# Edge and scan stage: VectorE weighs the gathered rows behind the product that reads the last state

### What is the reference?

```python
# edges: for each edge a score per head, and weighted rows summed by target
e     = leaky_relu(s_src[src] + s_tgt[tgt], 0.2)
exp_e = exp(e - max(e))
denom = segment_sum(exp_e, tgt)
agg   = segment_sum(proj[src] * attn[:, :, None], tgt)

# scan over the nodes (in order of degree), 16 states for each of 256 channels
dA  = exp(dt[:, :, None] * A)
dBx = (dt * xc)[:, :, None] * Bm[:, None, :]
h   = dA_t * h + dBx_t          # step
y_t = h @ C_t
...
```

### Which lines change?

In the odd states `weigh` moves behind `read`; the two semaphore increments that stood between them (`da_f`, `bb_f`) now come ahead of `weigh`. The even states are issued in the order of before.

```diff
                     dbx_at = ch.n
-                    if q:
-                        weigh(g)
-                    else:
+                    if not q:
                         at = leaky(g, at)
                     if n or not first:
                         if n:
                             ch.after(scanned)
                             dve.sem_inc(da_f, 1)
                         ch.after(dbx_at)
                         dve.sem_inc(bb_f, 1)
                         read((n - 1) % NS, first)
                     else:
                         ch.after(dbx_at)
                         dve.sem_inc(bb_f, 1)
-                    if q == 0:
+                    if q:
+                        weigh(g)
+                    else:
                         exponents(g, at)
```

### What does the profiler show before the change?

How to read it: one execution, slowest core, us unless ns; L and a number is a source line. 1 busy time by engine, 2 the same in 40 slices (tenths; PEclk the granted TensorE clock), 3 DMA queues, 4 the chain that set the end, 5 groups by cost and what they waited for, 6 DMA issues and landing times. The chain is left out here.

```text
span 3449.6 us, 37804 instructions
## 1 busy us (share of the span) xinstructions
PE 2432.4 (71%) x10077; PEld 1592.3 (46%) x10077; DVE 2290.0 (66%) x3286; ACT 1434.8 (42%) x3338; POOL 1828.8 (53%) x1607
## 2 busy tenths in 40 slices
PE   7884067637888888888888846878850399999532
PEld 6732033214444444444444424656640288888310
DVE  7786278859999999999999947887840000000366
ACT  2394055635656666566656523343320022222100
POOL 6486622257777777777777735454207411111463
PEclk8898588869999999999999977888965699999655
DMA  5352433366667766666666752232132466666543
GB/s 175 134 207 31 167 111 124 125 197 191 196 189 198 202 196 193 196 195 191 199 198 192 199 128 65 79 106 73 48 112 103 146 213 204 216 206 206 154 148 103
DMA packets 426947, 544.39 MB, mean 158 GB/s; under 512 B 142590, under 2 KB 367625, under 8 KB 416137
## 3 DMA queue, kind: packets, MB, share of 16 engines
q0 software_dynamic: 67152, 221.92, 21.8%
q1 hardware_dynamic: 213146, 173.73, 16.7%
q10 hardware_dynamic: 146576, 147.87, 13.2%
HBM read 311.81 MB, written 231.58 MB: 158 GB/s over the span
## 5 line engine op out<-in xcount | busy, mean ns | idle before, releaser
L1236 POOL DMA_INDIRECT run_pay<-table,run_ids x798 | 960.4, 1204 | 247.0 <-issue 224.2
L1314 PE MATMUL run_ep<-run_pay,run_mask 128*128 128x260 f32 x1568 | 449.2, 406 | 54.5 <-ACTq L1421 54.4
L1571 DVE TENSOR_TENSOR_SCAN run_hh<-run_da,run_dbx 128x898 f32<-128x898 f32 x224 | 452.9, 2022 | 0.0
L1420 ACT ACTIVATE run_ob<-run_ep 128x260 f32<-128x260 f32 x784 | 301.3, 384 | 312.7 <-PE run_ep L1314 274.1
L2369 DVE COPY exp_xT<-exp_tr 128x512 f32<-128x512 f32 x64 | 44.3, 692 | 567.7 <-PE exp_tr L2301 564.1
L1304 PE MATMUL run_ys<-run_hc,k_ident 128*128 128x448 f32 x896 | 413.2, 590 | 1.8 <-DVE run_hc L1528 1.8
L1314 PEld LDWEIGHTS run_ep<-run_pay,run_mask 128*128 128x128 f32 x1568 | 284.7, 195 | 224.8 <-issue 147.6
L1396 ACT ACTIVATE run_da<-run_dt,run_a_neg 128x448 f32 (+1 forms) x450 | 273.1, 654 | 0.0
L2341 ACT ACTIVATE exp_hT<-exp_hp,exp_w 128x256 f32<-128x256 f32 x256 | 100.5, 475 | 370.4 <-PE exp_hp L2311 370.4
L1528 DVE TENSOR_TENSOR run_hc<-run_hh,run_cc 128x896 f32<-128x896 f32 x224 | 242.5, 1082 | 16.3 <-PE run_cc L1277 2.4
L1520 DVE TENSOR_TENSOR run_pay<-run_pay,run_wp 128x1792 f32<-128x1792 f32 x112 | 225.5, 2014 | 35.5 <-ACT run_pay L1402 35.5
(11 more groups left out here) (379 smaller groups left out, 4522.8 us busy)
## 6 DMA issues: line engine op xcount, KB each, us to landing
agg_d<-run_ob ACTq DMA_DIRECT2D x112, 910.0 KB, 4.8
disp_d<-prj_zero SPq DMA_DIRECT2D x16, 1024.0 KB
exp_xt<-disp_d SPq DMA_DIRECT2D x64, 256.0 KB, 7.8
eout_d<-exp_yo ACTq DMA_DIRECT2D x64, 256.0 KB, 2.2
dtu_d<-min_dtu SPq DMA_DIRECT2D x15, 896.0 KB, 3.6
run_pay<-table,run_ids POOLq DMA_INDIRECT x798
szq_d<-min_szq SPq DMA_DIRECT2D x14, 896.0 KB, 4.6
run_szq<-szq_d SPq DMA_DIRECT2D x14, 896.0 KB, 6.1
```

Source lines behind the costliest of these rows:

```text
L1236: pool.indirect_dma_start(pay[:, g % RING, k, :], None, A["table"], bass.IndirectOffsetOnAxis(ids[:, g % GPC, k:k + 1], 0)).then_inc(gat[g ...
L1314: pe.matmul(ep[:, k % EB, 0:ROW], mask[:, g % 2, k, :], pay[:, g % RING, k, :], start=True, stop=True).then_inc(ep_r, 1)
L1420: ch.step(act.activation(ob[:, g % 2, k, :], ep[:, k % EB, 0:ROW], ACT.Copy))
L1571: ch.mark(dve.tensor_tensor_scan(hh[:, q, :, :].rearrange("p a t -> p (a t)"), da[:, q, :, :].rearrange("p a t -> p (a t)"), dbx[:, q, :, ...
```

### How fast was the old version?

| what | value |
|---|---|
| time, median of 3 runs | 3448.72 us (3447.73 to 3451.47) |
| the profiled execution: its own time, its span | 3451.52 us, 3449.6 us |
| busy: TensorE, VectorE, ScalarE, GpSimd | 71%, 66%, 42%, 53% of the span |
| `weigh`, x112 | 225.5 us, 2.01 us each |
| `read`, x224 | 242.5 us, 1.08 us each |
| scan, x224 | 452.9 us, 2.02 us each |

### What was expected?

VectorE was taken to bound the stage, busy 84.44 of a chunk's 90 us. With no work added or removed, 1.08 us saved in each of 13 chunks, 14 us, gave 3435 us, range 3414 to 3450.

### Faster or slower?

The kernel needs nearly the same time, 0.35% more.

The changed kernel takes 3460.26 us (median of 8 runs, 3457.88 to 3466.99), the kernel before 3448.94 us beside it (8 runs, 3446.68 to 3451.78). The ratio is 1.0035, with a 95% interval of 1.0024 to 1.0046: slower by about 12 us. The profiled execution has a span of 3462.9 us.

What follows compares the result with a forecast made beforehand.

Steps and rivals of the forecast that it cites:

- In the other groups the weights are in time and the order costs nothing: Groups of a chunk outside the three neighbouring ones with late weights: the new order was put at no cost.
- the 35.5 us of waiting for weights: VectorE's weighing waiting for ScalarE's weights, over the run, in three neighbouring groups per chunk from the second; most would stay.
- a ring that VectorE doesn't shorten: ScalarE and TensorE in the three late groups: nothing there waits for VectorE, weighings follow at 11.38 and 11.29 us.
- about 1.08 us in a chunk: Overlap of one reading product at the first of three late weighings; at the next two VectorE waits again.
- The gain of 14 us: Whole run: about 1.08 us saved in each of 13 chunks, with 35.5 us as upper end.
- The way to slower that was named: TensorE idles longer, products slow once more per chunk: 2.2 us, 28 less 14 over 13 chunks, 3463 us; slower 0.12.

### Why was the prediction wrong?

The main cause of the 12 us: moving the weighing laid bare a wait of VectorE for its own `dbx`, about 0.3 us in each odd state. The increment that frees the row of B (`bb_f`) stands behind a wait for the end of `dbx`, ahead of the reading product. Before, the weighing, which needs no `dbx`, was issued between the two, and by its end `dbx` had long been done. Now nothing lies between, so VectorE lets `dbx` finish before it starts the reading product: from the start of `dbx` to the start of the next instruction it is 1.28 us instead of 0.98 in the five groups of a chunk whose weights were in time. In the other three (states 5, 7 and 9) it was 1.97 to 2.14 us, because the weighing waited for its weights there, and is 1.31 to 1.32. An odd state that never waited for anything went from 5.85 to 6.16 us. With the order of the change kept and the wait moved behind the reading product the kernel took 3440.07 us, 0.34% below the kernel before; with the old order and the wait alone added it took 3471.06 us, 0.55% above.

- "In the other groups the weights are in time and the order costs nothing" is the step that failed: this term, put at nothing, measured 1.58 us in a chunk, 21 us over 13 chunks. No work was added, as the forecast said, but a wait changed its neighbours. The forecast looked only at what the two moved instructions wait for from other engines, and passed over the waits and increments between them, though the diff shows them. In the trace before, the gap could be foreseen: in the even states only a small step (the leaky step, 0.17 us) stands between `dbx` and the reading product:

```profile
1978.79 1.07 DVE L1550 TENSOR_TENSOR run_dbx<-run_u,run_bb 128x896 f32<-128x896 f32 x1
1979.79 0.17 DVE L1507 SCALAR_TENSOR_TENSOR run_z<-run_z 128x28 f32<-128x28 f32 x1
1980.09 1.09 DVE L1528 TENSOR_TENSOR run_hc<-run_hh,run_cc 128x896 f32<-128x896 f32 x1
```

  The product started 0.23 us after the end of `dbx` (1980.09 against 1979.86 us). That gap of 0.22 to 0.23 us stands in most even states of all five kernels; what moving the wait would bring there, no run shows.
- That most of the 35.5 us of waiting for weights would stay as waiting, because ScalarE and TensorE run a ring that VectorE doesn't shorten, and only about 1.08 us in a chunk be kept: right but for the place of the wait. The weighing itself waits no more (0.0); the wait is all at the rows of C, where the forecast had it at both. In the changed kernel the weights still come 11.36 us apart, and states 6 and 8 together grow by 0.77 us in waits for rows of C. With the bare wait moved behind the reading product the states 5 to 9 of a chunk save 2.08 - 1.07 = 1.01 us.
- The gain of 14 us: with the wait moved behind the reading product the kernel took 13 us less than the kernel before, near the forecast in part by luck: by the traces a whole chunk saves 0.84 us, 10.9 us over 13 chunks, and the first chunk, for which the forecast had nothing, gives 1.1 us more.
- The way to slower that was named, TensorE idling and falling to the slow pace once more in each chunk, for 3463 us, comes near the measured time by luck: it wasn't the cause. TensorE did become slower: the granted clock of the stage fell from 0.94 to 0.92, and the state additions took 431.6 us instead of 413.2, 1.4 us more for each of 13 chunks, where 2.2 were named. In both kernels, in the chunk shown, the 8 slow products come right after TensorE sat idle for VectorE (1.98 and 0.70 us before the change, 1.60 and 0.70 us after). They took 5.51 and 5.73 us at a granted clock of 0.54 and 0.50, the lower of the two levels of 1.2 and 2.4 GHz or near it; a little later, at 1.00, 4 took 1.67 us. But with the bare wait taken away the clock was 0.93, the state additions took 423.3 us, the waits for rows of C were 18.4 us, more than the changed kernel's 16.3, and the time was 24 us less. And with the old order and the wait alone the clock was 0.94 and the state additions took 411.9 us, as before, and the kernel lost 18 us.

The sum, from the ends of the scans in the two traces: the odd states without late weights lose 1.58 us in a chunk, states 5, 7 and 9 gain 1.50 (their own bare wait already taken off), states 6 and 8 lose 0.77, the rest loses 0.16. That is 1.01 us for each of 13 chunks, and 1.4 us in the first: 14.5 us by the traces, 12 by the ratio of the runs. What makes up the 0.16 us, no run shows.

What the wait costs is measured here: 1.28 us from the start of `dbx` to the next start with it, 0.98 us without. The Trainium skill, "VectorE: DVE Perf Modes", section "The DRAIN you can't avoid", says of eight chained copies that "the semaphore costs nothing extra here". For these products of 128x896 elements the traces differ, so the measurement decides. The same section's remark that "a next op that is not held starts earlier" does agree: without the wait the next instruction started 0.07 us ahead of the end of `dbx`.

### What carries over to other kernels?

When an instruction is moved in an engine's program, look at the waits on that engine's own results next to it: what stood between a producer and the wait for it was hiding the wait, here 0.3 us each time, in all 112 groups. A wait that only serves to free a buffer is better placed behind an instruction that doesn't need it, as long as the engine that fills the buffer doesn't become late: here the move took 24 us off, while VectorE's waits for rows of B grew from 1.7 to 3.8 us over the stage. And where the late input comes from a ring of other engines, moving the waiting instruction gains once, by what is put in its place (a product of 1.08 us here, of which states 5 to 9 of a chunk kept 1.01), not the whole wait.

### What was not expected of the hardware?

- A wait of VectorE for its own last instruction cost 0.25 to 0.30 us in each place, behind instructions of 1.05 us: 0.22 to 0.23 us between the end of `dbx` and the start of the reading product, or 0.18 us ahead of the weighing (the profile calls that idle and names `dbx`), and the overlap of 0.07 us that is otherwise there. Of the 112 places in the changed kernel the profile lists 110.
- States 6 and 8 grew as VectorE saved time ahead of them, by waits for rows of C: 8.90 us before, 9.67 with the change, 9.97 without the bare wait. Of the 2.08 us that VectorE saved in states 5, 7 and 9 in that last run, the ring of the other engines took back 1.07: two weighings lie 11.29 us apart there, as two do in the kernel before.
